# Attention with q and k turned by VectorE from block loads, a one-pass spread and two banks for the small products

**Profile.** How to read it: one execution, slowest core, us unless ns; L and a number is a source line. 1 busy time by engine, 2 the same in 40 slices (tenths; PEclk the granted TensorE clock), 3 DMA queues, 4 the chain that set the end, 5 groups by cost and what they waited for, 6 DMA issues and landing times. The chain is left out here.

```text
span 2722.4 us, 50377 instructions
## 1 busy us (share of the span) xinstructions
PE 2221.4 (82%) x15500; PEld 1545.4 (57%) x15500; DVE 1470.1 (54%) x2269; ACT 1192.6 (44%) x1396; POOL 1148.1 (42%) x712
## 2 busy tenths in 40 slices
PE   4079994999879999999998508999587953999978
PEld 1079993777634555455544307998364531666646
DVE  4933334776634444443453593333584568666667
ACT  2022223666567666766673102222123433666622
POOL 2034443777757656765663103444001112444400
PEclk9589996999989999999998858999798975999989
DMA  4859944666632222222220456994301100000001
GB/s 154 328 165 300 300 110 129 200 201 188 190 124 82 71 77 69 89 67 76 69 89 8 150 217 192 303 299 85 106 31 56 58 31 23 24 31 31 24 28 46
DMA packets 246786, 328.35 MB, mean 121 GB/s; under 512 B 12577, under 2 KB 213665, under 8 KB 234017
## 3 DMA queue, kind: packets, MB, share of 16 engines
q1 hardware_dynamic: 228256, 301.93, 33.8%
q0 software_dynamic: 18432, 25.18, 4.9%
HBM read 230.60 MB, written 100.66 MB: 122 GB/s over the span
## 5 line engine op out<-in xcount | busy, mean ns | idle before, releaser
L1129 POOL TENSOR_TENSOR attn_total<-attn_total,attn_pr 128x1024 f32<-128x1024 f32 x128 | 303.9, 2374 | 206.1 <-ACT attn_pr L1151 198.0
L1146 ACT ACTIVATE attn_pr<-attn_pS 128x1024 f32<-128x1024 f32 x256 | 248.1, 1021 | 224.9 <-PE attn_pS L1184 224.9
L1151 ACT ACTIVATE attn_pr<-attn_pr 128x2048 f32<-128x2048 f32 x128 | 244.8, 1912 | 9.8
L1196 PE MATMUL attn_pO<-attn_pr,attn_qkv 128*64 128x512 f32 x1024 | 248.0, 605 | 1.3 <-ACT attn_pr L1151 1.3
L869 POOL TENSOR_TENSOR heads_rn<-heads_ss,const_minus_half 128x16 f32<-128x16 f32 x64 | 207.0, 3248 | 78.0 <-DVE heads_ss L825 77.3
L631 PE MATMUL moe_b_pH<-moe_b_xgT,moe_b_w 128*128 128x128 f32 x1536 | 185.7, 280 | 0.0
L631 PE MATMUL moe_a_pH<-moe_a_xgT,moe_a_w 128*128 128x128 f32 x1536 | 185.1, 280 | 0.0
L631 PEld LDWEIGHTS moe_b_pH<-moe_b_xgT,moe_b_w 128*128 128x128 f32 x1536 | 176.9, 194 | 7.9 <-issue 7.9
L631 PEld LDWEIGHTS moe_a_pH<-moe_a_xgT,moe_a_w 128*128 128x128 f32 x1536 | 176.3, 193 | 7.9 <-issue 7.9
L1125 POOL TENSOR_TENSOR attn_total<-attn_pr 128x1024 f32<-128x1024 f32 x64 | 152.3, 2380 | 60.9 <-ACT attn_pr L1151 56.4
L938 PE MATMUL heads_pc<-heads_w,heads_xT 128*128 128x512 f32 x384 | 153.3, 399 | 8.7 <-DVE heads_xT_lo L818 8.7
(11 more groups left out here) (411 smaller groups left out, 4823.0 us busy)
## 6 DMA issues: line engine op xcount, KB each, us to landing
moe_a_w<-in_w SPq DMA_DIRECT2D x48, 1024.0 KB, 6.1
qkv<-heads_qkv SPq DMA_DIRECT2D x96, 512.0 KB, 3.3
attn_qkv<-qkv SPq DMA_DIRECT2D x64, 768.0 KB, 4.4
moe_b_w<-in_w SPq DMA_DIRECT2D x48, 1024.0 KB, 6.1
moe_a_w<-in_w SPq DMA_DIRECT2D x48, 256.0 KB, 8.8
moe_b_w<-in_w SPq DMA_DIRECT2D x48, 256.0 KB, 8.8
all_x<-x SPq DMA_DIRECT2D x16, 512.0 KB, 5.9
gz<-mamba_proj_gz SPq DMA_DIRECT2D x32, 256.0 KB, 2.0
```

What stands on the lines that cost most here:

```text
L1129: pool.tensor_tensor(total[:, p], total[:, p], pr[:, b, :, j, :], ALU.add).then_inc(added, 1)
L1146: act.activation(pr[:, p % 2, :, j, :], pS[:, j % 2], ACT.Tanh).then_inc(tanh_ready, 1)
L1151: act.activation(keys, keys, ACT.Exp, scale=CLAMP * DH ** -0.5).then_inc(exp_ready, 1)
L1196: last = pe.matmul(pO[rows, :], qkv[:, p % 4, j, 2, rows], pr[:, p % 2, v, j, :], start=(j == 0), stop=(j == GT - 1))
```

**Old kernel.**

| what | before |
| --- | --- |
| median of three runs | 2726.31 us (2725.0 to 2728.23) |
| the profiled execution, its own time | 2724.11 us |
| span of its records | 2722.4 us |
| mean granted TensorE clock | 0.91 |
| ScalarE tanh (L1146), x256, mean of one | 1021 ns |
| ScalarE exp (L1151), x128, mean of one | 1912 ns |
| GpSimd adds (L1125, L1129), x192, mean of one | 2374 to 2380 ns |
| VectorE on q and k (L1055 to L1063), x256, mean of one | 681 to 745 ns |
| VectorE reciprocal (L1077), x16, mean of one | 3358 ns |
| TensorE product with Wo (L1217), x512, busy in all | 121.9 us |
| first and last scores (L1184) start at | 768.9 us and 1465.8 us |
| VectorE's first wait in `attend`, for the load of Wo | 18.8 us |
| load of one pair's q, k and v | 768 KB, x64, 4.4 us to landing |

**Computes.**

```python
x = _rmsnorm(tokens, norm_w)
q = x @ Wq
k, v = jnp.split(x @ Wkv, 2, axis=-1)          # then split into 16 heads of 64
q = _head_rmsnorm(q, q_gamma)                  # unit length, times (gamma + 1) * 8
k = _head_rmsnorm(k, k_gamma)
sim = jnp.einsum('bhid,bhjd->bhij', q, k)
sim = jnp.tanh(sim / 50.0) * 50.0
attn = jax.nn.softmax(sim * 64 ** -0.5, axis=-1)
out = jnp.einsum('bhij,bhjd->bhid', attn, v)
return out.transpose(0, 2, 1, 3).reshape(b, n, 1024) @ Wo
```

**Patch.** q, k and v are stored as three separate planes. q and k are loaded in blocks: 32 rows of the tile take 32-value runs (128 bytes) of the tokens, so that VectorE's transpose of 32 x 32 blocks completes the turn; it writes into one PSUM bank (`flat`), first q, and after the copy of the last pair's values, k. v is loaded on its own. TensorE's transposes are gone. The spread product takes reciprocals rounded for one pass, with the rounded part in two rows of every head and the remainder in two more, both multiplied at once by a matrix with two ones. The small uses go through two banks in turn and are placed one by one in other slots. The load of `Wo` has a semaphore of its own and comes last of the first loads.

```diff
-                            sp.dma_start(qkv_dram[bass.ds(n, 1), :, t * P:(t + 1) * P, a, :].rearrange("n q p d -> p (n q) d"),
+                            sp.dma_start(qkv_dram[bass.ds(n, 1), :, a, t * P:(t + 1) * P, :].rearrange("n q p d -> p (n q) d"),
...
-        qkv = s.sb("qkv", [P, 4, GT, 3, P])
+        qk = s.sb("qk", [P, 4, 2, SEQ])
+        vs = s.sb("vs", [P, 4, GT, P])
...
+        rec_both = s.sb("rec_both", [P, SEQ], F32R)
         column = s.sb("column", [P, 2, 32])
-        spread = s.sb("spread", [P, 4, 2, DH])
-        turned = s.ps("turned", [P, 2, SEQ])
+        second = s.sb("second", [P, 1])
+        spread = s.sb("spread", [P, 4, 2, DH], F32R)
         pS = s.ps("pS", [P, 2, 2, SEQ])
+        flat = s.ps("flat", [P, SEQ])
         pO = s.ps("pO", [P, SEQ])
-        px = s.ps("px", [P, SEQ])
-        landed = s.sem("landed")
-        qkv_landed = s.sems("qkv_landed", 4)
+        px = s.ps("px", [P, 2, SEQ])
...
-        later = [((0, 0), "spread", 2), ((0, 1), "spread", 3), ((1, 1), "sums", 1),
-                 ((2, 0), "spread", 4), ((2, 1), "spread", 5), ((3, 0), "spread", 6), ((3, 1), "spread", 7),
-                 ((4, 0), "out", 0), ((4, 1), "out", 1), ((5, 0), "out", 2), ((5, 1), "out", 3)]
-        own = [((6, 1), "sums", 0), ((7, 0), "spread", 0), ((7, 1), "spread", 1)]
+        later = [((0, 0), "spread", 0), ((0, 1), "spread", 1), ((1, 0), "spread", 2), ((1, 1), "spread", 3),
+                 ((2, 0), "sums", 1), ((3, 0), "spread", 4), ((3, 1), "spread", 5), ((4, 0), "spread", 6), ((4, 1), "spread", 7),
+                 ((5, 0), "out", 0), ((5, 1), "out", 1), ((6, 0), "out", 2), ((6, 1), "out", 3)]
+        own = [((7, 0), "sums", 0)]
...
+                def load_qk(n, p):
+                    for c in range(4):
+                        rows = slice(32 * c, 32 * c + 32)
+                        sp.dma_start(qk[rows, p % 4].rearrange("i a (b j) -> i (a b) j", j=32),
+                                     qkv_dram[bass.ds(n, 1), p, 0:2, :, rows].rearrange("n a (b i) j -> i (n a b) j", i=32)
+                                     ).then_inc(qk_landed[p % 4], 16)
+
+                def load_v(n, p):
+                    sp.dma_start(vs[:, p % 4], qkv_dram[bass.ds(n, 1), p, 2].rearrange("n (t p) d -> p (n t) d", p=P)
+                                 ).then_inc(v_landed[p % 4], 16)
...
+                            coming = (n, p + 4) if p < 4 else (n + 1, p - 4)
+                            wait_at(sp, k_turned, m + 1, ready)
+                            load_qk(*coming)
                             wait_at(sp, pv_ready, m + 3, ready)
-                            load(*((n, p + 4) if p < 4 else (n + 1, p - 4)))
-                        if p == 5 and not (isinstance(n, int) and n == 0):
-                            wait_at(sp, px_free, USES * n + 1, ready)
+                            load_v(*coming)
...
+                load_qk(0, 0)
                 sp.dma_start(gamma[:], gamma_dram).then_inc(landed, 16)
-                sp.dma_start(wo[:], wo_dram).then_inc(landed, 16)
+                load_v(0, 0)
+                for p in range(1, 4):
+                    load_qk(0, p)
+                    load_v(0, p)
+                sp.dma_start(wo[:], wo_dram).then_inc(wo_landed, 16)
...
-                def turn_pair(n, p):
+                def turn_q(n, p):
                     v, m = p % 2, PAIRS * n + p
+                    wait_at(dve, qk_landed[p % 4], 128 * n + (64 * (p // 4) + 64), ready)
+                    if not (isinstance(n, int) and m == 0):
+                        wait_at(dve, k_free, m, ready)
+                    if not (isinstance(n, int) and m < 2):
+
+                        wait_at(dve, score_ready, GT * m - GT, ready)
+                    dve.transpose(flat[:], qk[:, p % 4, 0, :]).then_inc(q_turned, 1)
                     wait_at(dve, q_turned, m + 1, ready)
-                    dve.tensor_scalar(qT[:, v, :], turned[:, 0, :], scale[:, p:p + 1], None, ALU.mult).then_inc(hi_ready, 1)
-                    wait_at(dve, k_turned, m + 1, ready)
-                    dve.tensor_copy(kT[:, v, :], turned[:, 1, :]).then_inc(hi_ready, 1)
+                    dve.tensor_scalar(qT[:, v, :], flat[:], scale[:, p:p + 1], None, ALU.mult).then_inc(hi_ready, 1)
                     wait_at(dve, hi_ready, 2 * m + 1, ready)
-                    dve.scalar_tensor_tensor(out=qT_lo[:, v, :], in0=turned[:, 0, :], scalar=scale[:, p:p + 1],
+                    dve.scalar_tensor_tensor(out=qT_lo[:, v, :], in0=flat[:], scalar=scale[:, p:p + 1],
                                              in1=qT[:, v, :].bitcast(F32), op0=ALU.mult, op1=ALU.subtract
                                              ).then_inc(q_free, 1)
+
+                def turn_k(n, p):
+                    v, m = p % 2, PAIRS * n + p
+                    wait_at(dve, q_free, m + 1, ready)
+                    dve.transpose(flat[:], qk[:, p % 4, 1, :]).then_inc(k_turned, 1)
+                    wait_at(dve, k_turned, m + 1, ready)
+                    dve.tensor_copy(kT[:, v, :], flat[:]).then_inc(hi_ready, 1)
                     wait_at(dve, hi_ready, 2 * m + 2, ready)
-                    dve.tensor_tensor(kT_lo[:, v, :], turned[:, 1, :], kT[:, v, :].bitcast(F32), ALU.subtract
+                    dve.tensor_tensor(kT_lo[:, v, :], flat[:], kT[:, v, :].bitcast(F32), ALU.subtract
                                       ).then_inc(k_free, 1)
...
-                def use(what, n, which, number):
+                def use(what, n, which, number, bank):
                     wait_at(dve, px_psum, number + 1, ready)
                     if what == "sums":
-                        dve.reciprocal(rec[:], px[:]).then_inc(rec_ready, 1)
-                        wait_at(dve, rec_ready, 2 * n + which + 1, ready)
+                        dve.reciprocal(rec[:], px[:, bank, :]).then_inc(rec_made, 1)
+                        wait_at(dve, rec_made, 2 * n + which + 1, ready)
                         dve.sem_inc(px_free, 1)
+                        dve.tensor_copy(rec_both[:], rec[:]).then_inc(rec_rounded, 1)
+                        wait_at(dve, rec_rounded, 2 * n + which + 1, ready)
+                        dve.scalar_tensor_tensor(out=rec_both[:], in0=rec_both[:].bitcast(F32), scalar=second[:, 0:1], in1=rec[:],
+                                                 op0=ALU.mult, op1=ALU.add).then_inc(rec_ready, 1)
                     elif what == "spread":
                         wait_at(dve, raw_kept, PAIRS * n + which + 1, ready)
-                        dve.tensor_tensor(o[:, which, :], raw[:, which, :], px[:], ALU.mult).then_inc(px_free, 1)
+                        dve.tensor_tensor(o[:, which, :], raw[:, which, :], px[:, bank, :], ALU.mult).then_inc(divided, 1)
+                        wait_at(dve, divided, PAIRS * n + which + 1, ready)
+                        dve.sem_inc(px_free, 1)
                     else:
                         x = x_all[:, bass.ds(n, 1), which, :].rearrange("p g d -> p (g d)")
-                        dve.tensor_tensor(x, x, px[:, 0:D], ALU.add).then_inc(px_free, 1)
+                        dve.tensor_tensor(x, x, px[:, bank, 0:D], ALU.add).then_inc(px_free, 1)
 
                 def batch(n):
                     for p in range(PAIRS):
+                        coming = None if last_pair(n, p) else (n, p + 1) if p + 1 < PAIRS else (n + 1, 0)
+                        if coming:
+                            turn_q(*coming)
                         if not (isinstance(n, int) and n == 0 and p == 0):
+                            here = use_at(*((n, p - 1, 1) if p else (n - 1, PAIRS - 1, 1)))
+                            if here:
+                                use(*here)
                             keep_raw(*((n, p - 1) if p else (n - 1, PAIRS - 1)))
+                        if coming:
+                            turn_k(*coming)
                         here = use_at(n, p, 0)
                         if here:
                             use(*here)
-                        if not last_pair(n, p):
-                            turn_pair(*((n, p + 1) if p + 1 < PAIRS else (n + 1, 0)))
-                        here = use_at(n, p, 1)
-                        if here:
-                            use(*here)
 
                 dve.sem_inc(pv_ready, 2)
...
+                        r = row(p, v)
+                        dve.tensor_tensor(spread[:, p, v, :], const.ident[:, r:r + 1].to_broadcast([P, DH]),
+                                          const.ident[:, r + 2:r + 3].to_broadcast([P, DH]), ALU.add).then_inc(spread_set, 1)
+                rows = const.ident[:].rearrange("p (c r) -> p c r", c=4)[:, :, 2:4]
+                dve.tensor_reduce(second[:], rows, AX.XY, ALU.add).then_inc(setup, 1)
+                dve.wait_ge(setup, 3)
+                dve.tensor_scalar(second[:], second[:], -1.0, None, ALU.mult).then_inc(setup, 1)
+                dve.wait_ge(setup, 4)
                 over_batches(dve, batch)
...
```

(94 more changed lines are left out.)

**Effect.** The edit saved 2.4% of the run time.

The changed kernel takes 2661.27 us (median of four runs, 2660.27 to 2664.69) where the one before takes 2725.65 us: a ratio of 0.9762, 95% interval 0.9749 to 0.9776. That is 64 us less; the forecast was 77 us less, at 2648 us, with a range that holds the time.

A forecast was written before the change was run, and what follows sets the result against it. TensorE was taken to set attention's pace, until ScalarE ends last in pairs with spreads alone. The sum -98 (batches) +5 (stalls) +16 (late wo) gave some -77 us: 2648 us, range 2615 to 2705.

The forecast's parts named there:

- What bounds the kernel: Attention: TensorE, busy 99 of each 100 us, sets the pace; what it loses shortens the stage until another engine ends last.
- ScalarE would end last: Pairs with spreads alone: TensorE would need 7.5 us, so ScalarE's four tanh and two exp, 7.9 us, finish later.
- A batch was put at 76 us: Eight pairs: four with spreads alone, two with sums (8.6 us), two with output products (13.7 us); 88 before by the same count.
- some 5 us of stalls around the reciprocals: Attention: time lost around the reciprocals, entered in the whole kernel's sum as +5 us.
- The spread: Spread product on TensorE, 1.05 us, becomes one pass: about 0.75 us goes, once per pair.
- The transposes: Eight per pair leave TensorE: 0.97 us a pair, from their start to the next scores.
- The loads: q and k become 4,096 packets of 128 bytes a pair: at most 8.3 us on 16 engines, within 9.5 us.
- The rival in which a 128-byte packet costs 40 ns: Loads of q and k become the limit at 11 us a pair, time 2765 us; slower was given 0.17.
- The bound of 29 ns: Loads of q and k: a 128-byte packet takes no more engine time than the 29 ns of 512-byte packets.
- The start: wo, which TensorE awaits first, stands behind four pairs of loads: about 35 us instead of 19, 16 us lost.

**Why the prediction was right, and where its sum was off.**

**The main cause.** The kernel got 64 us faster because TensorE, which was busy 99 of every 100 us of attention, lost the eight transposes of each pair: 0.97 us a pair, 7.8 us a batch of eight pairs, 62 us over 64 pairs. With the transposes on VectorE, but the spread product put back to two passes, a batch got 8.1 us shorter than before (82.27 us against 90.37), and the kernel took 2660.83 us, as fast as with the whole change (2661.27). The second bank and the new order of the small uses are in that kernel too, and neither was run on the kernel before; but there TensorE waited only 5.6 us in 520 us of the loop, so that they had no more than about 7 us to win in eight batches. The one-pass spread as built added nothing on top. It took another 5.0 us a batch off TensorE (0.43 us each instead of 1.05), and as much came back as waits for VectorE.

**The two savings do not add.** The other kernels, side by side (the two on the right and the lower left have two banks; in the upper right VectorE turns q and k as well, and TensorE's transposes are extra work that nothing reads):

| us | spread in two passes | spread in one pass |
| --- | --- | --- |
| transposes on TensorE | 2725.65 (the kernel before; one bank, old order) | 2683.26 (transposes of a constant put back) |
| transposes on VectorE | 2660.83 | 2661.27 |

Against the kernel before, the one with the one-pass spread gains 42 us and the one without TensorE's transposes 65, each with the second bank and the new order besides; both parts together gain 64, since TensorE, which waits for hardly anything in the first three corners, waits for VectorE in the last.

**What bounds the kernel** was right: with TensorE's work cut, the time fell. That ScalarE would end last in the pairs with spreads alone, at 7.9 us a pair, did not hold. Two of the four such pairs of a batch took 7.8 to 7.9 us, but ScalarE stood idle for 1.2 us in each and TensorE for 0.1; the other two, behind the sums, took 10.4 to 10.6 us, with 2.2 to 2.4 us of TensorE's waits for VectorE. A batch was put at 76 us and took 82.98, of which TensorE was at work for 78.1.

**The step that failed** is the term "some 5 us of stalls around the reciprocals", for which the prediction showed no working. TensorE's waits in six batches are 29.2 us, 27.2 of them behind the sums products, where they were 5.6 before; that is 4.9 us a batch, or about 39 us in eight, where they were 7. Behind each sums product VectorE takes the reciprocal (3.35 us), rounds it (0.43) and forms the remainder, what the rounding left off, before TensorE can go on with the spreads. The prediction gave the remainder no price of its own. It took 2.65 to 2.9 us in 12 of 16 cases, because its two inputs lie in SBUF and GpSimd was in the middle of an add (it began at 1087.12, the remainder at 1087.16 us). With one of the two inputs moved to PSUM the same instruction took 0.75 us in all 16 cases, 14 of which began during an add; with both in SBUF but no add running, as it was with eight transposes a pair put back on TensorE, it took 0.75 us too. That made the kernel only 7 us faster by the medians, because VectorE then stood 1.2 us behind its own wait for giving the bank back; with the bank given back later as well it took 2647 us, 14 us less than with the change alone. In the Trainium skill, SBUF — State Buffer, section Who interferes with whom, a VectorE instruction with two SBUF inputs contends with a GpSimd instruction that reads SBUF, and the order of issue decides which of the two is blocked. This trace agrees: 0.75 us free; 2.87 us behind an add of 2.36, ending 0.55 us after it; and 0.75 us in the two cases that began just ahead of an add, which then took 2.93 us instead of 2.38.

**Luck in the sum.** The forecast of 77 us less came within 13 us of the 64 because its errors ran both ways. TensorE's time without its waits fell by 11.3 us a batch, some 91 us in eight batches (put at 98 with the limit of ScalarE in it); its waits gave 32 us back (put at 5), the start 6 (put at 16), and the end, which was put at nothing, won 9. These add up to 62 us less.

**The spread** was put at 0.75 us saved and saved 0.62. **The transposes** were put at 0.97 us, and the 8.1 us a batch above bear this out. Eight of them a pair on TensorE again, all else as changed, cost only 22 us in all: they take the place of the waits (29.2 us in six batches, none with them), and at that pace the remainder met no add and took 0.75 us.

**The loads** were no limit. The rival in which a 128-byte packet costs 40 ns, and the loads set 11 us a pair, is out: a packet took 14.9 ns on average with all others counted in, and the trace's records of the 262,144 packets of 128 bytes have a mean of 12.9. The bound of 29 ns, taken from 512-byte stores, was twice too high. In the Trainium skill, DMA: Bandwidth & Descriptors, section Specifications, line rate needs 512 bytes or more. The trace agrees that short packets are dearer by the byte (28 ns for the packets of 512 bytes in the same loop, 12.9 for those of 128), but in the loop neither TensorE nor VectorE waits for a load: the load queue's packets took 43.0% of the 16 engines.

**The start** lost 6 us and not 16: the load of Wo, behind four pairs of block loads, let TensorE begin at 775.1 us instead of 768.9, again because the packets were cheap. **The end** was not in the sum: from the last scores to the next stage's first instruction the kernel needs 41 us where it needed 50. With one bank for the small uses it needed 49 again, so this gain is the second bank's.

**The second bank** was not valued in the forecast. With one bank the changed kernel took 2693 us, half of the gain: a batch took 3.2 us longer (86.18 us), some 26 us in eight, and the rest is the end. The transposes put on TensorE again then cost nothing (2692.7 us). Before, TensorE waited for its one bank 0.5 us at most at a time, 5.6 us in all; in the changed kernel with one bank it waited 13.6 us more in the same stretch for VectorE to give the bank back, and the second bank is what lets TensorE go on. With the transposes on TensorE as well a batch takes the same with one bank and with two (84.85 and 84.64 us), so the second bank is worth something in the loop only once TensorE has less to do.

What stays open: why 0.35 us of idle time was left ahead of the turning when the bank was given back later, so that the kernel won less than was counted; and whether the 0.8 us that TensorE still waits twice a batch after both repairs (9.5 us in 12 waits) could be won. In the trace of that kernel ScalarE works without a break from 1076.62 to 1088.2 us, across such a wait (TensorE's ends at 1085.50 us), so that ScalarE may set the pace there.

**What to carry to other kernels.**

When work moves from a full engine to a half-empty one, count not only that engine's busy time but the longest chain on it that the full engine waits for: here VectorE was 69% busy and still held TensorE up twice a batch. Value two savings on one engine together, as the second can turn into waiting once the first has freed it. Where GpSimd adds beside it, moving one operand of a VectorE instruction from SBUF to PSUM can take it from 2.87 to 0.75 us; what the kernel wins by it still depends on what VectorE waits for next.

**What the runs showed of the hardware.**

- VectorE with two SBUF inputs of 128 x 512: 0.75 us, or 2.65 to 2.9 us in the 12 cases where a GpSimd add was already running; with one input in PSUM 0.75 us in all 16 cases, 14 of them during an add. In the two cases where VectorE was the first to start, by 0.05 and 0.07 us, it took 0.75 us, and the add 2.93 us instead of 2.38.
- DMA packets of 128 bytes from DRAM to SBUF: 12.9 ns of an engine in the mean (14.9 with all others counted in); four pairs of them with v, and Wo behind them, landed within 22 us.
- VectorE turned 32 x 32 blocks of 128 x 512 float32 from SBUF to PSUM in 0.71 to 0.73 us, no longer than a multiply of that size (0.75).
- A wait of VectorE for its own last instruction, put right behind it, was followed by 1.21 us of nothing before the next instruction; moved behind that one, 0.35 us were left. Which part of the waiting takes the time, no run shows.
